# Attention with split fp32: the row sums of two steps on VectorE, and the weighting in matmuls of 448 and 224 columns

## The edit

The sums leave TensorE. VectorE adds up the rows of two steps in one tile, one beside the other, turns it in blocks of 32, adds across partitions, inverts 14 numbers a partition and spreads them back, in six pieces that stand between the value chunks. The probabilities' rounded part and remainder lie side by side, so the rounded values meet both in one matmul of 448 columns, and the values' remainder meets the rounded part in one of 224. ScalarE copies both halves out of the bank, POOL adds them, and VectorE multiplies by the reciprocals. In VectorE's order k_lo now comes ahead of the subtraction in the steps that make values, and the product of a step before those comes after the values. The tiles of the maxima and sums move into unused columns of another tile, and one exchange of queries between groups is queued later.

```diff
+        pt_both = pt[:, :].rearrange("p (c n) -> p c n", c=NCH)
+        pt_hi, pt_lo = pt_both[:, :, 0:R], pt_both[:, :, R:2 * R]
-        rinv = w_sb[:, R:2 * R]
...
-            def sums_lo(s):
-                pool.wait_ge(rs_hi_done, s + 1)
-                nc.gpsimd.tensor_tensor(rs_lo[0:CH, :], rs[0:CH, :], rs_hi[0:CH, :].bitcast(F32),
-                                        ALU.subtract).then_inc(rs_lo_done, 1)
+            def add_w(s):
+                pool.wait_ge(w_taken, s + 2)
+                nc.gpsimd.tensor_tensor(w_sb[:, 0:R], w_sb[:, 0:R], w_sb[:, R:2 * R], ALU.add).then_inc(w_summed, 1)
...
+                    if p == 3 and then == LAST:
+                        add_w(s - 1)
                     probs_lo(s)
-                    sums_lo(s)
-                    if p != 2:
-                        continue
-                    if then == NEXT_BATCH:
+                    if p == 2 and then == NEXT_BATCH:
                         for q in range(PARTS):
                             ctx_lo(b * PARTS + (L_LOOP[g] + q), PART_SLOT[q], q)
-                    elif then == NEXT_GROUP:
+                    elif p == 2 and then == NEXT_GROUP:
                         lo_part(L_SWITCH, SLOT[L_SWITCH], W4, wk_hi[:, :], wk_lo[:, :])
                         for q in range(PARTS):
                             ctx_lo(L_SWITCH + 1 + q, SLOT[L_SWITCH + 1 + q], q)
                         lo_part(L_SWITCH + 1 + PARTS, SLOT[L_SWITCH + 1 + PARTS], W4, wv_hi[:, :], wv_lo[:, :])
+                    if p != 2 or then != LAST:
+                        add_w(s)
...
-            def take_w(s):
+            def take_w(s, bank=W_BANK):
 
                 act.wait_ge(w_full, s + 1)
                 act.wait_ge(w_done, s + 1)
-                nc.scalar.activation(w_sb[:, :], banks[:, W_BANK, 0:2 * R], copy).then_inc(w_taken, 1)
+                nc.scalar.activation(w_sb[:, :], banks[:, bank, 0:2 * R], copy).then_inc(w_taken, 1)
 
...
-            def sums_hi(s):
...
-            def row_sum(s):
+            def row_sum(s, p):
                 dve.wait_ge(exp_done, s * KUSES + KUSES)
-                nc.vector.tensor_reduce(rs[0:CH, :], p4[0:CH, :, :, :].rearrange("p j r c -> p r j c"), AX.XY,
-                                        ALU.add).then_inc(rs_ready, 1)
-            def out_use(s, b, p, bank=None):
-                if bank is None:
-                    dve.wait_ge(w_taken, s + 2)
-                    src = w_sb[:, :]
-                else:
-                    dve.wait_ge(w_full, s + 1)
-                    src = banks[:, bank, 0:2 * R]
-                nc.vector.reciprocal(rinv, src[:, R:2 * R]).then_inc(rinv_ready, 1)
-                dve.wait_ge(rinv_ready, s + 1)
+                own = slice(p % 2 * R, (p % 2 + 1) * R)
+                nc.vector.tensor_reduce(rs[0:CH, own], p4[0:CH, :, :, :].rearrange("p j r c -> p r j c"), AX.XY,
+                                        ALU.add).then_inc(sum_step, 1)
+            def sums_turn(n, rows=2):
+                dve.wait_ge(sum_step, n * SUM_CHAIN + rows)
+                nc.vector.transpose(turned[:, :], rs[:, :]).then_inc(sum_step, 1)
+            def sums_quads(n, rows=2):
+                dve.wait_ge(sum_step, n * SUM_CHAIN + (rows + 1))
+                nc.vector.tensor_reduce(quad_rs[:, :], turned[:, :].rearrange("p (b n) -> p b n", n=32), AX.X,
+                                        ALU.add).then_inc(sum_step, 1)
+            def sums_gather(n, rows=2):
+                dve.wait_ge(sum_step, n * SUM_CHAIN + (rows + 2))
+                for q in range(QUADS):
+                    ins = nc.vector.tensor_copy(all_rs[0:32, q * 2 * RB:(q + 1) * 2 * RB],
+                                                quad_rs[q * 32:(q + 1) * 32, :])
+                ins.then_inc(sum_step, 1)
+            def sums_rows(n, rows=2):
+                dve.wait_ge(sum_step, n * SUM_CHAIN + (rows + 3))
+                for q in range(QUADS):
+                    ins = nc.vector.tensor_reduce(row_rs[q * 32:(q + 1) * 32, :],
+                                                  all_rs[0:32, :].rearrange("p (q b) -> p b q", q=QUADS), AX.X,
+                                                  ALU.add)
+                ins.then_inc(sum_step, 1)
+            def sums_invert(n, rows=2):
+                dve.wait_ge(sum_step, n * SUM_CHAIN + (rows + 4))
+                nc.vector.reciprocal(row_rs[:, :], row_rs[:, :]).then_inc(sum_step, 1)
+                dve.wait_ge(sum_step, n * SUM_CHAIN + (rows + 5))
+                nc.vector.tensor_copy(turned[:, :].rearrange("p (b n) -> p b n", n=32),
+                                      row_rs[:, :].unsqueeze(2).to_broadcast([128, 2 * RB, 32])).then_inc(sum_step, 1)
+            def sums_spread(n, rows=2):
+                dve.wait_ge(sum_step, n * SUM_CHAIN + (rows + 6))
+                nc.vector.transpose(rinv[:, :], turned[:, :]).then_inc(rinv_ready, 1)
+            def out_use(s, b, p, n):
+                dve.wait_ge(w_summed, s + 1)
+                dve.wait_ge(rinv_ready, n + 1)
                 nc.vector.tensor_tensor(qo3[:, p * REP:(p + 1) * REP, bass.ts(b, TQ)],
-                                        src[:, 0:R].rearrange("p (h t) -> p h t", h=REP),
-                                        rinv.rearrange("p (h t) -> p h t", h=REP),
+                                        w_sb[:, 0:R].rearrange("p (h t) -> p h t", h=REP),
+                                        rinv[:, p % 2 * R:(p % 2 + 1) * R].rearrange("p (h t) -> p h t", h=REP),
                                         ALU.mult).then_inc(w_done, 1)
...
+            def softmax_long(s):
+                k_lo_use(s + 1, 0)
+                for j in range(KUSES):
+                    subtract(s, j)
+                k_lo_use(s + 1, 1)
+                k_lo_use(s + 1, 2)
+                row_sum(s, 0)
+            def softmax_short(s):
+                subtract(s, 0)
+                k_lo_use(s + 1, 0)
+                subtract(s, 1)
+                subtract(s, 2)
+                k_lo_use(s + 1, 1)
+                k_lo_use(s + 1, 2)
+                row_sum(s, 1)
+            def values(v):
+                between = {3: sums_turn, 4: sums_quads, 5: sums_gather, 6: sums_rows, 7: sums_invert, 8: sums_spread}
+                for c in range(NCH):
+                    v_lo_use(v, c)
+                    if c in between:
+                        between[c](v)
             def body(it, g, b, then):
                 for p in range(PAIRS):
                     s = it * PAIRS + p
-                    subtract(s, 0)
-                    k_lo_use(s + 1, 0)
-                    subtract(s, 1)
-                    subtract(s, 2)
-                    k_lo_use(s + 1, 1)
-                    k_lo_use(s + 1, 2)
-                    row_sum(s)
-                    if p == 2 and then == LAST:
-                        break
                     if p % 2 == 0:
-                        for c in range(NCH):
-                            v_lo_use(it * 2 + p // 2, c)
+                        max_use(s + 1)
+                        spread_max(s + 1)
+                        out_use(s, b, p, it * 2 + p // 2)
+                        continue
+                    softmax_short(s)
                     max_use(s + 1)
                     spread_max(s + 1)
-                    out_use(s, b, p)
+                    softmax_long(s + 1)
+                    if then == LAST:
+                        break
+                    values(it * 2 + (p + 1) // 2)
+                    out_use(s, b, p, it * 2 + (p + 1) // 2)
                 if then != LAST:
                     return
                 s, v = it * PAIRS + 3, it * 2 + 1
+                for step in (sums_turn, sums_quads, sums_gather, sums_rows, sums_invert, sums_spread):
+                    step(v)
                 max_use(s)
+                out_use(s - 2, b, 1, v)
...
                     if c % CPK == 0:
                         pe.wait_ge(p_lo_done, s * KUSES + (c // CPK + 1))
-                    three(banks[:, bank, 0:R], vh[0:CH, c, i], vl[0:CH, c, i], pt_hi[0:CH, c, :], pt_lo[0:CH, c, :],
-                          c == 0, c == NCH - 1)
-                pe.wait_ge(rs_lo_done, s + 1)
-                nc.tensor.matmul(banks[:, bank, R:2 * R], ones_r[0:CH, :], rs_hi[0:CH, :], start=True, stop=False)
-                nc.tensor.matmul(banks[:, bank, R:2 * R], ones_r[0:CH, :], rs_lo[0:CH, :],
-                                 start=False, stop=True).then_inc(w_full, 1)
+                    nc.tensor.matmul(banks[:, bank, 0:2 * R], vh[0:CH, c, i], pt_both[0:CH, c, :],
+                                     start=c == 0, stop=False)
+                    ins = nc.tensor.matmul(banks[:, bank, 0:R], vl[0:CH, c, i], pt_hi[0:CH, c, :],
+                                           start=False, stop=c == NCH - 1)
+                ins.then_inc(w_full, 1)
```

More of the change, by code:

```diff
@@ L7 @@
+import itertools
 from contextlib import ExitStack
@@ L47 @@
 CHAIN = 11
+SUM_CHAIN = 8
 LOWEST = -3.0e38
```

(45 more changed lines are left out.)

## What the kernel has to compute

```python
def attention(query, value, wq, wk, wv, wo):      # B=8, tq=56, tk=1500, F=512
    q = (query @ wq).reshape(b, tq, 32, 128)
    k = repeat((value @ wk).reshape(b, tk, 8, 128), 4, axis=2)
    v = repeat((value @ wv).reshape(b, tk, 8, 128), 4, axis=2)
    scores = einsum('bqhd,bkhd->bhqk', q / sqrt(128), k)
    probs = softmax(scores, axis=-1)
    out = einsum('bhqk,bkhd->bqhd', probs, v).reshape(b, tq, 4096)
    return out @ wo
x = x + tanh(g_xattn[0]) * attention(layernorm(x), ctx, wq, wk, wv, wo)
x = x + tanh(g_ffn[0]) * ffn(layernorm(x))
```

## Baseline

| what | before |
|---|---|
| median of 3 runs | 1988.09 us (1983.01 to 1997.3) |
| profiled execution | 1987.27 us, span 1985.5 us |
| TensorE matmul (PE) busy | 1872.8 us, 94% |
| VectorE (DVE) busy | 1313.1 us, 66% |
| ScalarE (ACT) busy | 883.9 us, 45% |
| POOL busy | 829.1 us, 42% |
| PE matmuls | 12692 |
| granted TensorE clock, mean | 0.977 |

### One profiled run, no edit

How to read it: one execution, slowest core, us unless ns; L and a number is a source line. 1 busy time by engine, 2 the same in 40 slices (tenths; PEclk the granted TensorE clock), 3 DMA queues, 4 the chain that set the end, 5 groups by cost and what they waited for, 6 DMA issues and landing times.

```text
span 1985.5 us, 32957 instructions
## 1 busy us (share of the span) xinstructions
PE 1872.8 (94%) x12692; PEld 1707.7 (86%) x12692; DVE 1313.1 (66%) x2038; ACT 883.9 (45%) x1372; POOL 829.1 (42%) x457
## 2 busy tenths in 40 slices
PE   7999999999999999998899999999999999998988
PEld 6888888888899988898888889988888888887765
DVE  2156777777777676765777777766776767774455
ACT  3435454444535454435444443545444545443232
POOL 3225353452525352526445252535253535434352
PEclk9999999999999999999999999999999999999989
DMA  4511001010101010104301010101010100103300
GB/s 164 203 42 31 32 21 41 2 60 0 62 0 62 0 62 0 52 1 147 117 6 58 0 62 0 62 0 62 0 62 0 29 33 21 43 1 114 121 32 19
DMA packets 21617, 90.45 MB, mean 46 GB/s; under 512 B 2938, under 2 KB 2938, under 8 KB 19012
## 3 DMA queue, kind: packets, MB, share of 16 engines
q1 hardware_dynamic: 21572, 89.83, 13.1%
HBM read 81.56 MB, written 8.26 MB: 45 GB/s over the span
## 4 chain that ended last, share of the span: by engine, by line
PE 47%; DVE 30%; issue 12%; ACT 8%; POOL 1%; DMA 1%; DVEq 1%; SPq 0%
PE banks L976 16%; PE banks L977 16%; PE banks L978 15%; DVE mx L801 10%; DVE w_sb L848 5%; ACT p_sb L593 4%; DVE p_sb L831 3%; DVE row_mx L817 2%; DVE all_mx L813 2%; DVE quad_mx L809 2%; ACT k_hi L567 2%; DVE turned L804 2%; DVE turned L822 1%; DVE k_lo L787 1%; DVE rs L837 1%
## 5 line engine op out<-in xcount | busy, mean ns | idle before, releaser
L461 POOL TENSOR_TENSOR pt<-p_sb,pt 125x896 fp32r<-125x896 f32 x192 | 417.3, 2174 | 430.1 <-ACT pt L598 430.1
L976 PE MATMUL banks<-wv_hi,cx_hi 128*125 128x256 f32 x1536 | 434.8, 283 | 8.1 <-DVE v_lo L793 8.1
L977 PE MATMUL banks<-wv_lo,cx_hi 128*125 128x256 f32 x1536 | 432.9, 282 | 0.0
L978 PE MATMUL banks<-wv_hi,cx_lo 128*125 128x256 f32 x1536 | 431.7, 281 | 0.0
L976 PE MATMUL banks<-cx_hi,wk_hi 128*128 128x500 f32 (+1 forms) x832 | 339.4, 408 | 72.5 <-DVE k_lo L787 72.5
L793 DVE TENSOR_TENSOR v_lo<-banks,v_hi 125x256 fp32r<-125x256 f32 x384 | 156.8, 422 | 273.9 <-ACT v_hi L573 273.3
L977 PE MATMUL banks<-cx_lo,wk_hi 128*128 128x500 f32 (+1 forms) x832 | 334.5, 402 | 0.0
L978 PE MATMUL banks<-cx_hi,wk_lo 128*128 128x500 f32 (+1 forms) x832 | 334.3, 402 | 0.0
L430 POOL TENSOR_TENSOR cx_lo<-stage,cx_hi 128x1000 fp32r<-128x1000 f32 (+2 forms) x105 | 267.6, 2567 | 87.7 <-ACT cx_hi L527 78.4
L976 PEld LDWEIGHTS banks<-wv_hi,cx_hi 128*125 128x125 f32 x1536 | 288.4, 188 | 11.3 <-DVE v_lo L793 9.2
L977 PEld LDWEIGHTS banks<-wv_lo,cx_hi 128*125 128x125 f32 x1536 | 287.6, 187 | 1.7
(11 more groups left out here) (138 smaller groups left out, 3630.6 us busy)
## 6 DMA issues: line engine op xcount, KB each, us to landing
stage<-ctx SPq DMA_DIRECT2D x96, 500.0 KB, 4.5
stage<-wq SPq DMA_DIRECT2D x8, 1024.0 KB
stage<-wo SPq DMA_DIRECT2D x8, 1024.0 KB
q_dram<-qo SPq DMA_DIRECT2D x4, 896.0 KB, 7.1
o_dram<-qo SPq DMA_DIRECT2D x4, 896.0 KB, 3.5
qo<-q_dram SPq DMA_DIRECT2D x4, 896.0 KB, 4.7
qo<-o_dram SPq DMA_DIRECT2D x4, 896.0 KB, 6.6
stage<-wk SPq DMA_DIRECT2D x2, 1024.0 KB
```

Of the source, the lines that this page charges most:

```text
L461: nc.gpsimd.tensor_tensor(third_of(pt_lo, j), third(j), third_of(pt_hi, j).bitcast(F32), ALU.subtract).then_inc(p_lo_done, 1)
L976: nc.tensor.matmul(dst, ah, bh, start=first, stop=False)
L977: nc.tensor.matmul(dst, ah, bl, start=False, stop=False)
L978: return nc.tensor.matmul(dst, al, bh, start=False, stop=last)
```

## On the chip

New time over old: 0.9588, so faster.

The kernel after takes 1904.99 us (median of 4 runs, 1903.74 to 1918.62) against 1989.84 us of the kernel before beside it: a ratio of 0.9588, 95% interval 0.9532 to 0.9644. The ratio counts the run of 1918.62 us too, which had a granted clock of 0.982 where the others had 0.987; the two medians alone would give 0.957.

A forecast was written before the change was run, and what follows sets the result against it. TensorE, busy for 94% of the span, was taken as the bound, its largest loop wait being for k_lo. Waits 72.5 - 16 = 56 us plus 27 us of shorter work gave 83 us, so 1905 us, between 1875 and 1938.

The forecast's parts named there:

- the wait goes: TensorE's wait ahead of the third third of k, for VectorE's first k_lo, should go: 72.5 us in all.
- some comes back at the fifth value chunk: TensorE reaches the fifth value chunk sooner and waits for the first v_lo: 0.5 us a pair, 16 us.
- TensorE's own work shrinks by 27 us: On TensorE, weighting chunks go from 0.335 to 0.318 us and the sums' two matmuls go: 27 us over 64 steps.
- The rival that was named: POOL's subtractions delay VectorE's small copies; value banks late, TensorE waits 4 us a pair: 2033 us; slower by over 1% 0.03.

## Review

### Why the total was right, and which terms were not

The kernel went from 1989.8 to 1905.0 us. The forecast was 1905 us, but two of its terms were wrong and cancelled to within 1 us, which is luck.

**Main cause.** VectorE now reaches the first k_lo (the remainder of the first third of k, which frees the bank for the last third) without a reciprocal, a product and a third of a subtraction ahead of it, 2.85 us in the trace before. TensorE's wait for it fell from 72.5 to 3.6 us. With k_lo put behind the three subtractions alone, and everything else as in the kernel after, the time was 1985.8 us, 0.998 of the kernel before: the wait was 78.3 us and the gain was gone, but for 5 us by the median. The new order alone (that k_lo ahead of the subtraction, the product and the reciprocal behind the values), in the kernel before, gave 0.9826 of its time, or 34 us less. Added to it, the sums on VectorE (no long reciprocal in either kind of step) gave a further 0.008, about 16 us, and the shorter work on TensorE on top of both 0.016, about 31 us. These last two are worth little with k_lo late: they are in the kernel of 1985.8 us.

**The step "the wait goes"** held: 68.9 of 72.5 us.

**The step "some comes back at the fifth value chunk"** had the right place and too small a size. TensorE waits there for the first v_lo, the remainder of a value chunk that frees its bank: 0.5 us for each of 32 pairs of steps, 16 us in all, were forecast, and the waits for v_lo grew by 29.2 us. The row sum of 2.95 us ahead of the first v_lo sets it: with the row sum moved behind the third v_lo, no pair but the last of each of the two groups of heads waited there or ahead of it, and the pairs that did not meet POOL's long operations were 0.8 us shorter. What the forecast did not count is POOL. In six pairs, where four small copies in the chain of the maxima ran undisturbed (0.68 us), the wait was 0.55 to 0.58 us, close to the forecast; in 23 others, where the copies took 1.05 us and ended just behind a short operation of POOL, it was 0.89 to 0.95 us. Another 4.5 us of the growth lie in the last pair, where one wait is 7.6 us: there the sums' pieces and the maxima stand ahead of all value chunks in VectorE's order.

**What the forecast left out.** First, the waits had also cost clock. The 2304 matmuls of 500 columns took 559.45 us from start to start before and 530.25 after, 29.2 us less. A stretch of k with a wait of 2.02 us ran at a mean granted clock of 0.72, and the same work without a wait at 1.00; over the whole run the clock rose from 0.977 to 0.987. Not every wait was followed by the lower of the two clock levels: 17 of 33 were, and behind these the next twelve matmuls took 3.94 to 4.39 us in place of 2.82 to 2.85, which makes 24 of the 29 us. The length of the wait does not tell them apart (2.0 to 3.6 us for the 17, 1.7 to 2.5 for the others), and why these were hit stays open. Second, 13 us are lost outside the pairs. A wait after the last step rose from 4.5 to 13.6 us: two subtractions of VectorE ahead of it took 10.89 us in place of 2.43, as they now run beside two subtractions of POOL of 9.09 us together. That wait is 4.6 us with the new order alone and 13.5 us or more in each kernel that sums on VectorE; no run moved the two engines' work apart. A wait of 4.0 us for ScalarE's copy of the weighted values appeared between the groups; with the new order alone it was there too (6.1 us).

So the waits gave -68.9 + 29.2 + 9.1 + 4.0 = -26.6 us where -56 was forecast, and the faster k thirds, not forecast at all, gave -29.2.

**The step "TensorE's own work shrinks by 27 us"** came out as 31.0 (14.4 for the sums, 16.6 for the weighting), and with that work put back the kernel was 31 us slower by the ratios (34 by the medians). A chunk was forecast at 0.318 us and took 0.313: the matmul of 448 columns took 0.212 (forecast 0.206), and that of 224 columns behind it 0.101 instead of 0.112. The Trainium skill, TensorE: Matmul & The Clock Gate, section "LDWEIGHTS (loading the stationary operand)", has a weight load take its columns divided by 1.2 in ns; for 128 columns that makes an estimate of 107 ns. This trace agrees with it as the pace of short matmuls: in the weighting such loads start at least 0.108 us apart, and before the change the matmuls of 224 columns started 0.112 us apart. The 0.101 us behind a matmul of 448 columns lie below it, but there two loads share 0.313 us. No run changed the loads alone.

**The rival that was named,** VectorE's small copies held up by POOL until value banks come free late, does happen: the copies that gather the sums take 3.43 us instead of 0.68 in nearly every second pair. The wait did not reach TensorE there, because those copies stand behind the sixth v_lo, and a v_lo frees the bank of the fourth chunk behind it. With the row sum moved later the copies met three of POOL's subtractions, took 7.12 us, and TensorE waited 4.5 to 4.7 us in 14 pairs: 1971.0 us in place of 1905.0.

### What to carry to other kernels

On a busy engine, look for the operation that frees a buffer and see what stands ahead of it in its own engine's order; while such a release is late, shortening the waiting engine's work may gain little (5 us here by the median, with 31 us of work taken away). A wait of some 2 us can also cost clock behind it, here about 1.4 us behind every second one; and follow the new timing to the next release, which may give part of the gain back. Small copies or subtractions on VectorE should not be put where POOL runs long operations back to back.

### What was not expected of the hardware

Four copies of 32 by 14 on VectorE took 0.68 us alone, 3.43 us against two POOL subtractions back to back and 7.12 us against three, the held copies ending 0.02 us behind a subtraction of POOL. In the first case one copy took 0.75 us and the next 2.31, in place of 0.16 each. POOL's short additions and subtractions of 0.67 us do the same to copies of 32 by 7 (1.05 to 1.54 us). The Trainium skill, SBUF — State Buffer, section "SBUF: two separate sides", describes an exclusive lock on a port pair that both engines share, held for a whole instruction. These rows agree with it, and they show that a series of copies can be caught again by the next POOL instruction.

The run-to-run spread of the kernel with k_lo late goes with the clock: ten runs lay between 1969 us at a mean granted clock of 0.974 and 1997 us at 0.960.
